# Roundings dealt over two slots, and a program of its own for the last graph's second layer

### What does this kernel compute?

```
# layer 0: attention with 16 heads, biased by 2*adj
q, k, v = heads(x @ Wq.T), heads(x @ Wk.T), heads(x @ Wv.T)
a = q @ k.T * D**-0.5 + 2 * adj;  a = -inf in rows that are all zero
o = softmax(a) @ v  -> x = layernorm(x + o @ Wo.T)
# layer 1: one of 4 experts for each graph, batch norm over the graphs of an expert
top1 = argmax(x.mean(axis=nodes) @ router_w + router_b)
out = adj @ (x @ expert_w[top1])
y = relu(batch_norm_by_expert(out) * gamma[top1] + beta[top1])
result = layernorm(x + y)
```

### What does the change do?

In slots 7 and 8 the four roundings of x1 on ACT go one to a step (they went two to a step at the end of slot 7), the low parts wait for two of them each, one DVE scaling goes ahead of a reduction, and the router gets the other bank, so that another attention product waits for it. The last graph's second layer gets programs of its own on PE, ACT and DVE: layer norm by tile, S by column of tiles as the low parts come, the router in the middle of S, the expert's weights loaded in four parts, and statistics taken from the PSUM bank. The moments of the first 15 graphs are summed ahead of the last one's; the last graph's affine values are made first. `act_tail` also has layer norm's root and the rounding tile by tile; `norm` in `dve_tail` is the old arithmetic on one tile.

```diff
@@ -32,6 +32,7 @@
...
+HIGH_AT = {(7, 1): (0,), (7, 2): (1,), (7, 3): (2,), (8, 0): (3,)}
...
@@ -253,10 +254,14 @@
 
             if b < 0 and task in AHEAD[2:EARLY]:
                 return o_bank[AHEAD.index(task) - 2]
-            if b == B and task[0] in ("O-", "S-"):
+            if b == B and task[0] == "O-":
                 return (s_bank + t_bank)[task[1]]
+            if b == B and task[0] == "S-":
+                return (p_bank + [o_bank[1], s_bank[0]])[task[1]]
+            if b == B and task[0] == "M-":
+                return (t_bank + [s_bank[1], p_bank[0]])[task[1]]
             if task[0] in ("sum-", "route-"):
-                return o_bank[0]
+                return o_bank[task[0] == "route-" and b < B]
             return p_bank[bank_of[task]]
 
         def wo_home(b):
@@ -305,10 +310,16 @@
                 wait(eng, act_pt, b, STEPS - len(DVE_COPIES), 0)
                 wait(eng, dve_pt, b, len(DVE_COPIES), 0)
             elif c == 0 and b == B and name == "S-":
+                wait(eng, act_mixed, b, DT, -DT)
+                wait(eng, dve_scaled, b, PAIRS, 0)
+                wait(eng, dve_y, b, NT, 1 - NT)
+            elif c == 0 and b == B and name == "M-":
                 wait(eng, dve_y, b, NT, 0)
             elif c == 0 and name == "sum-":
                 wait(eng, dve_scaled, b, PAIRS, 3 if kind[2] else 0)
-            elif c == 0 and name != "route-":
+            elif c == 0 and name == "route-":
+                wait(eng, dve_scaled, b, PAIRS, 4 if kind[2] else 0)
+            elif c == 0:
                 wait_bank(eng, b, task, kind, kind_before)
             if name[0] in "QK":
                 which = "QK".index(name[0])
@@ -332,6 +343,8 @@
             elif name == "O-":
                 if c == 0 and i == 0:
                     wait(eng, ld_wo, b, 16, 0)
+                    wait(eng, dve_ot, b, PAIRS, -1 if b == B else 0)
+                if c == 0 and i == NT // 2 and b == B:
                     wait(eng, dve_ot, b, PAIRS, 0)
                 mm = three_pass(eng, bank[:, :], lambda h: ot[:, h, c, i * P:(i + 1) * P],
                                 lambda h: wo_home(b)[:, h, c, :], c, c == DT - 1)
@@ -348,13 +361,17 @@
             elif name == "S-":
                 if c == 0 and i == 0:
                     wait(eng, pool_at, b, NT, 0)
+                if b == B and i == 0:
+                    wait(eng, dve_lo["X"], b, NT, c + 1 - NT)
                 mm = three_pass(eng, bank[:, :], lambda h: (x1t, x1_lo_home(b))[h][:, c, i * P:(i + 1) * P],
                                 lambda h: adj_home(b)[:, h, c, :], c, c == NT - 1)
             else:
                 if i == 0:
                     wait(eng, dve_lo["S"], b, DT, c + 1 - DT)
-                if c == 0 and i == 0:
+                if c == 0 and i == 0 and b < B:
                     wait(eng, ld_ex, b, 16, 0)
+                if i == 0 and b == B:
+                    eng.wait_ge(ld_part[c], 16)
                 mm = three_pass(eng, bank[:, :], lambda h: slot_a[:, h, c, i * P:(i + 1) * P],
                                 lambda h: sup[:, h, c, :], c, c == DT - 1)
             if c == 3 and name != "route-":
@@ -398,10 +415,12 @@
                                    att[:, u % 4, j, m * P:(m + 1) * P], ident[:, :])
             mm.then_inc(pe["turn"], 1)
 
-        def pe_pv(eng, b, pair, routed):
+        def pe_pv(eng, b, pair, has_prev):
 
             g, bank = (pair % PAIRS) // 2, o_bank[pair % 2]
-            if routed:
+            if pair == 4 and has_prev:
+                wait(eng, dve_mean, b, 1, 0)
+            if pair == 5 and has_prev:
                 wait(eng, dve_route, b, 4, 1 - 4)
...
+        def pe_tail(eng, b):
+
+            pe_pv(eng, b, -1, False)
+
+            def do(name, i, c):
+                pe_chunk(eng, b, (name, i), c, TAIL, LAST)
+
+            for i in range(NT):
+                for c in range(DT):
+                    do("O-", i, c)
+            for c in range(2):
+                for i in range(DT):
+                    do("S-", i, c)
+                do("sum-", 0, c)
+            for c in (2, 3):
+                do("sum-", 0, c)
+            for i in range(DT):
+                if i == DT // 2:
+                    do("route-", 0, 0)
+                do("S-", i, 2)
+            for i in range(DT):
+                do("S-", i, 3)
+            for i in range(DT):
+                for c in range(DT):
+                    do("M-", i, c)
+
         def pe_slot(eng, b, u, kind, kind_before):
             has_prev, has_next, attends = kind
+            if not attends:
+                if u == 0:
+                    pe_tail(eng, b)
+                return
             work = plan(u, kind) if u >= 0 else [[]] * HG
...
@@ -479,9 +528,9 @@
                 eng.activation(sup[:, 0, i, :], bank[:, :], ACT.Copy).then_inc(act_hi["S"], 1)
             elif name == "M-":
                 wait(eng, pe["M"], b, DT, i + 1 - DT)
-                if i == 0 and b == B:
+                if b == B:
                     wait(eng, st_mixed, b, 16 * DT, -16 * DT)
-                    wait(eng, dve_bn, b, BN_OPS, -BN_OPS)
+                    wait(eng, dve_bn, b, BN_OPS, 2 * i + 1 - BN_OPS)
                 eng.activation(x1[:, i, :], bank[:, :], ACT.Copy).then_inc(act_mixed, 1)
 
...
+        def act_x1_high(eng, b, u, j):
+
+            for t in HIGH_AT.get((u, j), ()):
+                wait(eng, dve_x1, b, NT, t + 1 - NT)
+                wait(eng, pe["S"], b, DT, -DT)
+                eng.activation(x1t[:, t, :], x1_home(b)[:, t, :], ACT.Copy).then_inc(act_hi["X"], 1)
+
...
+            root(0)
+            for t in range(1, NT):
+                root(t)
+                high(t - 1)
+            high(NT - 1)
+            for name in ("S-", "M-"):
+                for i in range(DT):
+                    act_task(eng, b, (name, i), TAIL)
+
         def act_slot(eng, b, u, kind, kind_before):
             has_prev, has_next, attends = kind
...
             work = plan(u, kind) if u >= 0 else [[]] * HG
             for j in range(HG):
-                if u == 7 and j >= 2 and has_prev:
-                    for t in (2 * j - 4, 2 * j - 3):
-                        wait(eng, dve_x1, b, NT, t + 1 - NT)
-                        wait(eng, pe["S"], b, DT, -DT)
-                        eng.activation(x1t[:, t, :], x1_home(b)[:, t, :], ACT.Copy).then_inc(act_hi["X"], 1)
                 if u == 2 and has_prev and attends:
                     if j == 0:
...
@@ -552,6 +634,8 @@
                 behind_pv = u % 2 == 0 and j == 0
                 if exps and behind_pv:
                     act_exp_step(eng, b, e)
+                if behind_pv and has_prev:
+                    act_x1_high(eng, b, u, j)
                 if attends and r >= 0 and r not in DVE_COPIES:
                     wait(eng, pe["turn"], b, STEPS, r + 1)
                     if behind_pv:
@@ -561,6 +645,8 @@
                                    ACT.Copy).then_inc(act_pt, 1)
                 if exps and not behind_pv:
                     act_exp_step(eng, b, e)
+                if not behind_pv and has_prev:
+                    act_x1_high(eng, b, u, j)
                 if isinstance(b, int) and b == 0 and (u, j) in SPLIT_HIGH:
...
@@ -722,8 +808,77 @@
             eng.wait_ge(dve_count, 3)
             eng.tensor_scalar(bn_share, bn_share, float(N), None, ALU.mult).then_inc(dve_count, 1)
 
+        def dve_tail(eng, b):
+
...
+            def low(t):
+                wait(eng, act_hi["X"], b, NT, t + 1 - NT)
+                if t == 0:
+                    wait(eng, pe["pv"], b, PAIRS, 0)
+                dve_low(eng, x1_lo_home(b)[:, t, :], x1_home(b)[:, t, :], x1t[:, t, :]).then_inc(dve_lo["X"], 1)
+
+            dve_scale(eng, b, -1)
+            wait(eng, act_ot, b, PAIRS, 0)
+            dve_low(eng, ot[:, 1, GROUPS - 1, 256:512], spread[:, :], ot[:, 0, GROUPS - 1, 256:512]).then_inc(dve_ot, 1)
+            dve_task(eng, b, ("O-", 0), TAIL)
+            for t in range(1, NT):
+                dve_task(eng, b, ("O-", t), TAIL)
+                norm(t - 1)
+                if t > 1:
+                    low(t - 2)
+            norm(NT - 1)
+            low(NT - 2)
+            low(NT - 1)
+            dve_task(eng, b, ("sum-", 0), TAIL)
+            dve_task(eng, b, ("route-", 0), TAIL)
+            dve_choose(eng, b)
+            for i in range(DT):
+                dve_task(eng, b, ("S-", i), TAIL)
+            dve_counts(eng)
+            dve_moments(eng)
+            for i in range(DT):
+                wait(eng, pe["M"], b, DT, i + 1 - DT)
+                eng.bn_stats(ln_raw[:, i, :], bank_at(b, ("M-", i))[:, :]).then_inc(dve_bn, 1)
+                wait(eng, dve_bn, b, BN_OPS, 2 * i + 1 - BN_OPS)
+                eng.bn_aggr(bn_mv[:, b - 1, i, :], ln_raw[:, i, :]).then_inc(dve_bn, 1)
+
+        def dve_moments(eng):
+
+            kept = slice(0, B - 1)
...
+            eng.tensor_tensor(by_expert,
```

(145 more changed lines are left out.)

### What did one profiled run look like?

The page is one execution under the profiler, slowest core; times in us unless marked ns, Lnnn a source line. Parts: engine busy times, 40 slices in busy tenths (PEclk is TensorE's granted clock), DMA queues, the critical chain, the costliest instruction groups (busy, mean ns, idle before and its releaser), DMA issues.

```text
span 2337.3 us, 48552 instructions
## 1 busy us (share of the span) xinstructions
PE 2180.3 (93%) x14496; PEld 1685.0 (72%) x14496; DVE 1673.4 (72%) x4280; ACT 1640.3 (70%) x3876; POOL 1759.8 (75%) x3212
## 2 busy tenths in 40 slices
PE   5779999999999999999999999999999999999864
PEld 3557777777777777777777777777777777776653
DVE  4576858677686867768686877768686776868558
ACT  2676767677776767677676867767776767767448
POOL 3688878787787878778787878878787877878326
PEclk8899999999999999999999999999999999999988
DMA  5897584756657475665758475665747566574878
GB/s 179 266 296 218 144 255 136 239 162 197 194 157 230 144 255 143 189 201 175 204 145 262 135 216 179 189 200 151 243 135 250 157 190 194 162 226 137 315 277 323
DMA packets 213187, 471.60 MB, mean 202 GB/s; under 512 B 41088, under 2 KB 49280, under 8 KB 206144
## 3 DMA queue, kind: packets, MB, share of 16 engines
q1 hardware_dynamic: 212160, 467.45, 64.9%
q10 hardware_dynamic: 768, 1.05, 0.2%
HBM read 269.11 MB, written 65.01 MB: 143 GB/s over the span
## 4 chain that ended last, share of the span: by engine, by line
PE 50%; POOL 29%; issue 8%; ACT 4%; DVE 3%; SPq 3%; DMA 1%; ACTq 0%; POOLq 0%; DVEq 0%
POOL fold L796 13%; PE t_bank L397 10%; POOL fold L798 9%; PE p_bank L297 9%; PE p_bank L296 9%; PE p_bank L295 9%; POOL fold L803 7%; PE o_bank L418 7%; PE s_bank L375 5%; SPq L827 2%; DVE att L599 1%; PE o_bank L409 1%; DMA qk_w<-qk_split 1%; SPq L833 0%; ACTq L827 0%
## 5 line engine op out<-in xcount | busy, mean ns | idle before, releaser
L796 POOL TENSOR_TENSOR fold<-att 128x256 f32<-128x256 f32 x1024 | 757.2, 739 | 316.5 <-DVE nmax L599 209.6
L599 DVE CUSTOM_DVE_ANT_0 att<-s_bank,adj_t 128x512 f32<-128x512 f32 x1024 | 695.5, 683 | 357.1 <-PE s_bank L375 356.1
L492 ACT ACTIVATE att<-att,nmax 128x512 f32<-128x512 f32 x1024 | 738.5, 722 | 172.7 <-POOL fold L796 161.4
L559 ACT ACTIVATE pt<-t_bank 128x512 f32<-128x512 f32 x832 | 488.7, 595 | 327.2 <-PE o_bank L418 217.4
L397 PEld LDWEIGHTS t_bank<-ident,att 128*128 128x128 f32 x4096 | 498.7, 141 | 198.5 <-issue 73.0
L397 PE MATMUL t_bank<-ident,att 128*128 128x128 f32 x4096 | 625.3, 275 | 17.2 <-ACT pt L559 12.7
L798 POOL TENSOR_TENSOR fold<-fold 128x128 f32<-128x128 f32 x1024 | 507.0, 495 | 80.3
L375 PE MATMUL s_bank<-k_stack,q_stack 128*128 128x512 f32 x1024 | 495.3, 484 | 30.5 <-DVE nmax L599 20.4
L803 POOL TENSOR_TENSOR fold<-fold 128x64 f32<-128x64 f32 x1024 | 361.8, 353 | 80.2
L418 PE MATMUL o_bank<-pt,v 128*32 128x256 f32 x4096 | 249.5, 384 | 9.4 <-ACT pt L559 7.1
L375 PEld LDWEIGHTS s_bank<-k_stack,q_stack 128*128 128x128 f32 x1024 | 196.1, 192 | 56.6 <-DVE nmax L599 40.7
(11 more groups left out here) (371 smaller groups left out, 3628.3 us busy)
## 6 DMA issues: line engine op xcount, KB each, us to landing
q_stack<-qk_t SPq DMA_DIRECT2D x1024, 64.0 KB, 3.6
k_stack<-qk_t SPq DMA_DIRECT2D x1008, 64.0 KB, 2.0
qk_w<-qk_split SPq DMA_DIRECT2D x121, 512.0 KB, 5.1
slot_a<-expert_split SPq DMA_DIRECT2D x16, 2048.0 KB, 8.0
slot_b<-vo_split SPq DMA_DIRECT2D x15, 2048.0 KB, 7.7
slot_a<-vo_split SPq DMA_DIRECT2D x15, 2048.0 KB, 10.0
stage<-in_xT SPq DMA_DIRECT2D x16, 1024.0 KB, 5.7
adj_t<-in_adj SPq DMA_DIRECT2D x64, 256.0 KB, 8.3
```

The costliest lines, as they stand in the source:

```text
L492: eng.activation(att[:, u % 4, j, :], att[:, u % 4, j, :], ACT.Exp, bias=nmax[:, u % 4, j:j + 1], scale=-1.0, accum_out=rsum[:, u % 4, j:j ...
L559: eng.activation(pt[:, j, :, (u % 2) * P:(u % 2 + 1) * P], t_bank[r % 2][:, :].rearrange("p (m n) -> p m n", m=NT), ACT.Copy).then_inc(act ...
L599: eng.tensor_tensor_reduce(out=att[:, u % 4, j, :], in0=s_bank[r % 2][:, :], in1=adj_t[:, t, :], scale=-2.0, scalar=3.0e38, op0=ALU.add, o ...
L796: eng.tensor_tensor(fold1[:, :], a[:, 0:256], a[:, 256:512], ALU.add).then_inc(pool_fold1, 1)
```

### How long did it take before?

| | before |
|---|---|
| time, median of 3 runs (range) | 2344.46 us (2341.33 to 2346.16) |
| profiled execution: time, span | 2339.27 us, 2337.3 us |
| busy PE, DVE, ACT, POOL | 93%, 72%, 70%, 75% |
| granted PE clock, mean | 0.979 of full |
| last graph's own second layer, by the chain of waits: first O product, end of its last M product | 2197.85 us, 2247.27 us |
| last stage: its first instruction on the chain | 2254.69 us |

### What happened to the run time?

Run time went down by 0.79%.

| | before | after |
|---|---|---|
| time, median (range) | 2344.12 us (2341.33 to 2346.16), 6 runs | 2325.07 us (2323.85 to 2327.90), 6 runs |
| ratio of after to before, 95% interval | | 0.9921 (0.9909 to 0.9934) |
| profiled execution: time, span | 2339.27 us, 2337.3 us | 2323.89 us, 2322.1 us |
| busy PE, DVE, ACT, POOL | 93%, 72%, 70%, 75% | 94%, 72%, 71%, 76% |
| granted PE clock, mean | 0.979 | 0.975 |

The kernel is 19.05 us faster by the medians, 15.4 us by the two profiled executions; the one of before is 4.9 us under the median of its runs. Its runs beside the later experiments had medians of 2342.59 and 2340.38 us, so that a few us of the 19 are scatter.

What follows compares the result with a forecast made beforehand. TensorE was taken to set the pace through 15 graphs, then one chain and a last stage paced by ScalarE. 2344.5 - 9 (slots 7 and 8) - 11 (tail) gave about 2324 us, 2313 to 2335 in 8 of 10 cases.

Steps and rivals of the forecast that it cites:

- 9 us in slots 7 and 8: Slots 7 and 8 of 14 graphs: scaling moved up gives 5 us, two other waits gone 10; 9 of 15 counted.
- 11 us in the last graph's own second layer: Last graph's tail: M ending 8 us sooner, statistics 0.6 us, moments' sums and products 2.4 us; together 11 us.
- a wait taken from it shortens the run: 300 to 2180 us: TensorE hardly waits, so removing its wait shortens the run unless another takes its place.
- the three waits, 18.3 us: TensorE's waits in slots 7 and 8: scaling 8.2 us, copies behind paired roundings 5.7, router's first sum 4.4.
- The router's wait: TensorE's wait for the router's first sum, 4.4 us in total, which should go.
- The discount from 15 to 9 us: Slots 7 and 8: only 9 of 15 us counted, because GpSimd's folds and VectorE would end some steps instead.
- an exception for another wait: First 15 graphs: a wait taken from TensorE brings nothing if another takes its place; no size given.
- the term for the load: Tail: load asked for near 2218.5, parts land about 2226 to 2230 behind fetches, M ends near 2239.2, 8 us sooner.
- the router in the middle of S brings the load forward: Last graph: the expert's load is asked for near 2218.5 us; before, it started at 2226.23.
- M's first row took the low clock into the load: Tail: M's first row runs beside the landing parts, taking the low clock (0.58) into that wait.
- 3.0 were forecast: Tail: statistics without the copy ahead of them save 0.6 us; moments' sums and products shrink, 2.4 us.
- The way to slower: Dealt roundings hold up two copies or exponentials of 0.6 us per graph, 18 us against 11: 2351 us; slower 0.03.

### Why was the prediction right or wrong?

The forecast was 2324 us, from 9 us in slots 7 and 8 and 11 us in the last graph's own second layer and what follows it up to the last stage (the tail). Measured were 2325.07 us, and in the traces 7.0 and 9.2 us. That the time came within 1.1 us although the two terms gave 16.2 us of their 20 is in part luck: the median that the forecast started from, 2344.46 us, lay above those of later runs of the same kernel, 2342.59 and 2340.38 us. Two steps of the sum did not hold.

- **The main cause of the outcome** is two gains of about the same size. One is the router's other bank, by which an attention product in slot 10 no longer waits for VectorE's first router sum: put into the kernel before by itself, it shortened the distance from one router's choice to the next from 134.13 to 133.59 us, 7.6 us over 14 graphs, and the kernel by 6.8 us by the medians (2333.61 in place of 2340.38). The other is the last graph's own order: by itself it took the stretch from VectorE's scaling of the last attention product to the last stage from 58.3 to 49.2 us, and the kernel to 2332.23 us in place of 2342.59.
- **That TensorE sets the pace, so that "a wait taken from it shortens the run", failed.** Of the three waits, 18.3 us, those for the scaling and for the copies (13.9 us) were expected to bring most of the gain. They added nothing: with the router's bank alone they stood in full and the graphs were as short as with the whole change. For some 60 of the 134 us of a graph the chain of waits runs through GpSimd's folds, and PE's waits beside it are slack by that reading; no run changed the folds. The router's wait, 0.34 us a graph, stood at the place where the chain goes back to PE, and without it a graph was shorter by more than its length, 0.54 us. The discount from 15 to 9 us named GpSimd's folds, but as what would end some steps, not as what paces the whole stretch; it made the term nearly right for a wrong reason. The page of the profile of before had the hint, 29% of the chain on GpSimd. The Trainium skill says, in Perfetto Trace Analysis, section Optimization Strategies, that where the matmul engine idles one should work on the engines that block the critical path; this trace agrees, with 13.9 us of PE's idle time outside that path whose removal added nothing.
- **What became of the waits:** the forecast made an exception for another wait that takes the place of the first, and one did. PE's wait for the score evictions rose from 8.0 to 29.5 us. With one of VectorE's low parts moved a step on, it fell from 26.6 to 14.1 us (300 to 2120 us) and the distance stayed at 133.6 us. So the new wait was slack too.
- **The tail's size, 11 us, was 1.8 us too large, in the term for the load.** The four parts of the expert's weights were forecast to land at about 2226 to 2230 us on the clock of before; put on that clock (6.47 us added for the earlier end of the attention) PE had them from 2227.8 to 2231.9. M then ended 6.3 us sooner, not 8. The forecast put their landing down to the queue of fetches ahead. That was only partly so: with two fetches moved behind the load the queue was empty and the first part landed 4.8 us after it was asked for, not 8.2, yet the last stage began no sooner (49.3 us behind the scaling, against 49.1), since the parts still came spread out and PE ran M in pieces at the low clock. The Trainium skill says, in DMA: Bandwidth & Descriptors, section Queues, rings and completion order, that each DMA engine takes the descriptors of one ring in their order; the 3.4 us between those two first landings agree.
- **The steps that held:** the router in the middle of S brings the load forward: it was asked for at 2219.4 us on the clock of before, where the forecast had 2218.5. With the router put behind S, the expert was picked 4.1 us later and the last stage began 3.0 us later. M's first row took the low clock into the load: a granted clock of 0.50 and 0.60 in the windows up to 2225 us, 1.00 behind. From M's end to the last stage it was 7.4 us before (2247.27 to 2254.69) and 4.5 us after (2234.52 to 2239.01), 2.9 us less where 3.0 were forecast.
- **The way to slower** (dealt roundings that hold up copies and exponentials in their steps, 18 us) did not show: none of the 14 distances got longer. By the chain the roundings lie in GpSimd's stretch, where they had room.

What stays open: whether the dealt roundings and the earlier scaling bring anything without the router's bank; which of the tail's other pieces (O started 2.0 us sooner, layer norm by tile, S by column) brings how much, as only the place of the router and the queue were tried by themselves; and whether the load would end sooner in one piece. The kernel before had its single load of 2 MB 8.2 us after it was asked for, with the fetches done; the four parts, with nothing ahead of them, took 10.8 us.

### What carries over to other kernels?

Look for the place where the chain of waits passes from one pacing engine to the next: a short wait there was worth more than its length, while three times as much waiting time of the busiest engine, in a stretch that by the chain another engine paces, added nothing. The waits of an engine that is 93% busy are not a list of gains; a wait counts when the chain runs through what ended it. And data that land piece by piece help only if the reader can use them at full rate: asking for them earlier moved the end, emptying the queue ahead of them did not.

### What did the runs show of the hardware?

A load into an idle DMA queue was little quicker than one behind fetches: with the fetches of two graphs moved behind it, four parts of 512 KB, asked for from 2214.15 us on, were all with PE 10.8 us later (2224.94), against 12.4 us (2212.94 to 2225.39) behind the fetches, with the engines at a share of 1.05. With the fetches moved, TensorE's granted clock stayed at 0.50 to 0.53 from 2220 to 2229 us while it worked with gaps of 0.36 and 0.98 us between pieces of M, after 2.73 us of idle; in the changed kernel, after 6.21 us of idle and with one gap of 0.23 us, it was at 1.00 in the window from 2225 us on. And the same idle time did not always leave the same clock: after 1.95 us of it ahead of O the kernel before went on at 1.00, while with the changes of slots 7 and 8 alone the clock fell to 0.56 in the window from 2191 to 2194 us.
